# A two-layer gated cross-attention and mixture-of-experts kernel: dispatch by a slot table and row gathers, vectors loaded as rows, expert loads spread, two root rounds, an addition put behind another

## The chip, the cores and the metric

The kernel runs on one core of one Trainium2 chip, as one program with one launch. The metric is the device time of an execution in microseconds. An execution's time is a little more than the span that the profile shows, from the first to the last instruction.

## The reference, cut to what matters

The stream `x` has 16 sequences of 112 rows of 256 numbers, `ctx` 16 of 375 rows. All is fp32. `xattn` of layer 0 has layer norms before and after, and a mask on the keys; that of layer 1 takes the keys as they are and mixes its result with its input.

```
x = x + tanh(g_xattn[0]) * xattn_0(layernorm(x), ctx, mask)
x = x + tanh(g_ffn[0])   * ffn_0(layernorm(x))
x = x + tanh(g_xattn[1]) * xattn_1(layernorm(x), ctx)
x = x + tanh(g_ffn[1])   * ffn_1(layernorm(x))

ffn_0(n): e = argmax(n @ router); s = sigmoid(score of e)        # 8 experts, F = 704
          (silu((s*n) @ w1[e]) * ((s*n) @ w3[e])) @ w2[e]
        + (silu(n @ ws1) * (n @ ws3)) @ ws2                      # shared expert
ffn_1(n): two best of 8 experts, F = 512, weights from a softmax of their two scores,
          each (silu(n @ W3[e]) * (n @ W1[e])) @ W2[e], plus a shared expert of the same form
```

## The kernel before

Five instruction streams are written out by hand, one for each engine; semaphores alone order them. The work goes through these stages: setup, attention of layer 0, its shared expert, its routed experts, then the same for layer 1, and the last sums.

*Setup.* Six vectors of 256 numbers are loaded as columns (`col`, L645), one number a partition in two columns, from ScalarE's queue. TensorE turns the weights of q and k (L869), folds the vectors in (L877 to L895), and ScalarE copies the products. GpSimd loads eleven small inputs. SyncE's queue loads `ctx` and `x`, and ScalarE's queue the mask.

*Attention* is a software pipeline of 25 rounds, written out without a loop. In round i the engines work on different sequences: VectorE takes statistics of sequence i+4, normalizes x of i+3 (L1303), reads the scores of i (L1245), divides the result of i-2 (L1366), and, in layer 0, updates x of i-3 (L1312). Reciprocal roots for all statistics of a round are found on VectorE by three rounds of Newton's method (`newton`, nine small instructions, L1224 to L1229, one placed between each two of the other instructions). GpSimd adds an offset vector to the x of sequence i+3 (L1661) once that sequence is normalized. ScalarE makes the normalized rows of i-4 (L750), copies what TensorE turns, and stores these rows to `xn_rows` in HBM (L703). In layer 0 it also issues the loads of seven experts, one at each of the rounds 0, 2, 5, 7, 9, 11, 13, and GpSimd fills a table `dispatched` in HBM with zeros in rounds 1 to 3. TensorE computes scores (L929), turns rows (L941 to L981, L1025) and the router's scores (L994). Loads of `ctx` wait for a free buffer.

*Shared expert.* 448 rows are a group; there are four. TensorE makes gate and up products (L1076) a chunk of 128 features at a time, and the product back (L1061) one chunk behind. ScalarE takes silu. For group 0 it also copies up, and GpSimd multiplies the two (`shared_middles`, L1672); for later groups VectorE multiplies (`middles`, L1515), in a hardware loop. VectorE adds a group's result to x (`results`, L1522), and the next group's products back wait for that. In layer 1 the fourth group runs after the routed experts.

*Dispatch.* VectorE works out, during group 0, each row's place in a list sorted by expert (`dispatch`, L1402 to L1500), each expert padded to a multiple of 128 places. Then SyncE loads the normalized rows back from HBM four sequences at a time (L568), GpSimd multiplies them by the gate in layer 0 (L1710), puts the row's number behind each row as a 257th value, and scatters 112 rows at a time into `dispatched` (`four`, L1714): 16 scatters in layer 0, 32 in layer 1. The eighth expert of layer 0 is loaded after them, since the dispatch tables lie where it goes.

*Routed experts.* Places are worked off in tiles of 128: 21 in layer 0, 35 in layer 1. SyncE loads a tile from `dispatched` (L590, a ring of four), TensorE turns it (L1108), makes gate and up (L1124), turns the product (L1147) and makes the product back (L1139) with the weights of the tile's expert, whose number it reads into a register. VectorE copies the result out (L1545), and GpSimd scatters its rows to `returned` by the numbers in column 257 (L1733). Tiles 0 to 3 and the last ones are written out; those between run in a hardware loop of four (`run_tiles`).

*End.* `back` loads the rows of `returned`, two to a token, VectorE adds them with their weights (L1588, L1591), and SyncE stores.

## Time and profile before

| what | us |
|---|---|
| three runs | 953.60, 955.27, 955.74; median 955.27 |
| the profiled execution | 956.97 |
| its span | 955.2 |

| stage | from to, us | TensorE busy, us | VectorE busy, us | granted clock |
|---|---|---|---|---|
| setup | 0 to 42 | 23.15 | 16.94 | 1.00 |
| attention 0, until the loads settle | 42 to 75 | 30.23 | 23.87 | 1.00 |
| attention 0, the rest | 75 to 172 | 78.08 | 87.75 | 0.91 |
| shared 0, groups 1 and 2 | 205 to 263 | 58.00 | 10.14 | 1.00 |
| routed 0 | 298 to 485 | 184.13 | 40.92 | 0.98 |
| attention 1 | 505 to 622 | 107.52 | 84.54 | 0.97 |
| shared 1, group 2, and the wait for rows | 664 to 702 | 21.49 | 5.81 | 0.84 |
| routed 1 | 702 to 924 | 212.99 | 38.49 | 0.95 and 1.00 |
| end | 924 to 955 | 20.17 | 18.38 | 0.91 |

The profile shows one execution. The granted clock is that of TensorE, as a share of full speed. Where an engine's busy time fills a stage, that engine sets its length; where none does, the time lies in waits.

### The profile page before, as it was taken

The numbers are of one execution on the slowest core, as the hardware profiler recorded it, in microseconds if no ns is written. First come the engines' busy times: TensorE is split into PE (matmuls) and PEld (weight loads), VectorE is DVE, ScalarE is ACT, GpSimd is POOL, SyncE is SP. The second block draws the span as 40 slices with busy tenths as digits, with TensorE's granted clock in tenths as the row PEclk, the third lists the DMA queues.
The fourth block names the chain that finished last, engine by engine and source line by source line (L and its number), as shares of the span: only waits on it lengthen the run. The fifth ranks groups of instructions, "written<-read, shape, count | busy, mean of one in ns | idle before, by whom it ended". The sixth has DMA issues, their size and how long they took to land.

```text
span 955.2 us, 13752 instructions
## 1 busy us (share of the span) xinstructions
PE 849.0 (89%) x3810; PEld 587.4 (61%) x3811; DVE 376.6 (39%) x1482; ACT 287.9 (30%) x685; POOL 181.9 (19%) x236
## 2 busy tenths in 40 slices
PE   2997996799998999999959999789659999999995
PEld 2786885455554676776747888556425555555553
DVE  1688998511111222222247776762101111111117
ACT  0476773230111122121215455332112222222221
POOL 3031110146600011110121100016511111111121
PEclk9998998799998999999979999889969999999998
DMA  6498763102361011001245474214411111111117
GB/s 161 133 283 245 256 208 128 48 11 77 113 200 56 23 34 31 30 28 33 87 114 187 158 249 152 97 44 116 135 42 44 40 39 44 44 44 39 44 51 208
DMA packets 64848, 97.34 MB, mean 102 GB/s; under 512 B 9152, under 2 KB 44224, under 8 KB 64800
## 3 DMA queue, kind: packets, MB, share of 16 engines
q1 hardware_dynamic: 33632, 43.99, 16.3%
q10 hardware_dynamic: 23600, 31.71, 10.0%
q0 software_dynamic: 7568, 21.05, 6.8%
q8 instruction: 23, 0.38, 0.2%
q14 instruction: 25, 0.20, 0.1%
HBM read 70.96 MB, written 25.76 MB: 101 GB/s over the span
## 4 chain that ended last, share of the span: by engine, by line
PE 70%; DVE 10%; DMA 9%; issue 6%; ACT 2%; POOL 1%; ACTq 1%; SPq 1%; DVEq 0%; POOLq 0%
PE ps L1124 24%; PE ps L1139 12%; PE ps L1076 10%; PE ps L1061 5%; PE ps L1147 3%; PE ps L929 3%; PE ps L1012 2%; PE ps L981 2%; PE ps L1006 2%; DMA work<-in_ctx_dram 2%; DMA fixed<-in_L_xattn_ln_a_g_dram 2%; PE ps L1108 1%; PE ps L959 1%; DMA dispatched<-work,ints 1%; POOL dispatched L1714 1%
## 5 line engine op out<-in xcount | busy, mean ns | idle before, releaser
L1124 PE MATMUL ps<-expert_weights,work 128*128 x616 | 235.4, 531 | 6.7 <-issue 6.4
L1124 PEld LDWEIGHTS ps<-expert_weights,work 128*128 128x128 f32 x616 | 114.1, 193 | 96.9 <-issue 66.0
L1555 DVE TENSOR_TENSOR work<-work,ps 128x352 f32<-128x352 f32 (+1 forms) x77 | 46.0, 597 | 252.8 <-PE ps L1124 195.9
L1733 POOL DMA_INDIRECT returned<-work x56 | 53.8, 961 | 403.1 <-DVE work L1545 403.1
L1139 PE MATMUL ps<-expert_weights,work 128*128 x532 | 128.2, 383 | 1.6 <-ACT work L838 1.6
L1139 PEld LDWEIGHTS ps<-expert_weights,work 128*128 128x128 f32 x532 | 99.1, 190 | 39.3 <-issue 25.3
L838 ACT COPY work<-ps 128x512 f32<-128x512 f32 x56 | 32.8, 585 | 213.3 <-PE ps L1147 213.3
L1076 PE MATMUL ps<-xn_turned,work 128*128 (+3 forms) x192 | 79.1, 560 | 0.4 <-ACT fixed L763 0.4
L831 ACT ACTIVATE work<-ps 128x352 f32<-128x352 f32 (+1 forms) x77 | 40.4, 524 | 100.1 <-PE ps L1124 100.1
L1661 POOL TENSOR_TENSOR x_stream<-x_stream,layer_constants 112x256 f32<-112x256 f32 x32 | 24.9, 779 | 193.6 <-DVE expert_weights L1303 171.7
L1545 DVE COPY work<-ps 128x256 f32<-128x256 f32 x56 | 23.8, 424 | 84.0 <-PE ps L1139 84.0
L1076 PEld LDWEIGHTS ps<-xn_turned,work 128*128 128x128 f32 (+1 forms) x192 | 35.4, 188 | 34.9 <-issue 34.2
L1076 PE MATMUL ps<-xn_turned,expert_weights 128*128 128x448 f32 (+1 forms) x128 | 52.3, 558 | 1.2 <-DVE work L1545 0.8
L1061 PE MATMUL ps<-work 128*112 128x256 f32 (+1 forms) x192 | 45.9, 383 | 0.7 <-DVE expert_weights L1441 0.7
L1061 PEld LDWEIGHTS ps<-work 128*112 128x112 f32 (+1 forms) x192 | 33.1, 176 | 16.5 <-issue 10.5
L1147 PE MATMUL ps<-fixed,work 128*128 128x128 f32 (+1 forms) x266 | 39.4, 277 | 1.5 <-DVE work L1555 1.5
L1108 PE MATMUL ps<-fixed,work 128*128 128x128 f32 x112 | 22.5, 285 | 20.4 <-DMA work<-dispatched 19.3
L1076 PEld LDWEIGHTS ps<-xn_turned,expert_weights 128*128 128x128 f32 x128 | 25.1, 198 | 22.8 <-issue 22.1
L1147 PEld LDWEIGHTS ps<-fixed,work 128*128 128x128 f32 (+1 forms) x266 | 30.2, 139 | 12.9 <-issue 6.6
L1012 PE MATMUL ps<-expert_weights,layer_constants 128*128 128x112 f32 x256 | 36.2, 287 | 1.5 <-ACT expert_weights L696 1.5
L1012 PEld LDWEIGHTS ps<-expert_weights,layer_constants 128*128 128x128 f32 x256 | 34.2, 201 | 3.6 <-issue 1.6
L1515 DVE TENSOR_TENSOR work<-layer_constants,ps 128x448 f32<-128x448 f32 (+1 forms) x18 | 11.2, 620 | 61.5 <-PE ps L1076 55.8
(253 smaller groups left out, 1219.0 us busy)
## 6 DMA issues: line engine op xcount, KB each, us to landing
expert_weights<-in_L_ffn_W_dram ACTq DMA_DIRECT2D x24, 512.0 KB, 4.7
work<-in_ctx_dram SPq DMA_DIRECT2D x32, 336.0 KB
expert_weights<-in_L_ffn_w_eDF_dram ACTq DMA_DIRECT2D x14, 704.0 KB, 5.6
work<-dispatched SPq DMA_DIRECT2D x56, 128.5 KB, 2.0
expert_weights<-in_L_ffn_w_eFD_dram ACTq DMA_DIRECT2D x7, 640.0 KB, 7.2
dispatched<-work POOLq DMA_DIRECT2D x1, 4480.0 KB, 26.4
xn_rows<-expert_weights ACTq DMA_DIRECT2D x32, 112.0 KB, 2.3
work<-xn_rows SPq DMA_DIRECT2D x32, 112.0 KB, 2.4
```

The source lines that it names most:

```text
L831: nc.scalar.activation(m.silu[:, h * l.FH:(h + 1) * l.FH], ps[:, h, 0:l.FH], ACT.Silu).then_inc(m.rsilu_ready.sem, 1)
L838: nc.scalar.copy(m.midT[:, 0:C1], ps[:, 5, :].rearrange("p (c t) -> p c t", c=C1)).then_inc(m.midT_a.sem, 1)
L929: ins = mm(ps[0:T, 4, 0:S], a.qT[:, v % 2, k], a.kT[:, v % 2, k], start=(k == 0), stop=(k == KD - 1))
L1012: ins = mm(ps[:, 3, h * T:(h + 1) * T], w[:, k, h * P:(h + 1) * P], a.tT[:, k], start=(k == 0), stop=(k == KD - 1))
L1061: ins = mm(ps[0:T, 4 + j, 0:D], m.midT_s[0:r, c, j * T:(j + 1) * T], m.ws_back[0:r, c], start=(c == 0), stop=(c == l.FC - 1))
L1076: ins = mm(ps[0:r, up_bank, 0:GN], m.ws_gu[:, half, k, c * P:c * P + r], xnT[:, k, bass.ds(g * GN, GN)], start=(k == 0), stop=(k == KD - 1))
L1108: ins = nc.tensor.transpose(ps[:, 4, k * P:(k + 1) * P], m.g[:, u, k * P:(k + 1) * P], ident)
L1124: ins = mm(ps[:, 2 * half + h, 0:l.FH], m.gT[:, u % 2, k], w.rearrange("p a f -> p (a f)"), start=(k == 0), stop=(k == KD - 1))
L1139: ins = mm(ps[:, 7, 0:D], m.midT[0:r, c], w, start=(c == 0), stop=(c == l.FC - 1))
L1147: ins = nc.tensor.transpose(ps[0:r, 5 + c // C1, (c % C1) * P:(c % C1 + 1) * P], m.mid[:, c * P:c * P + r], ident)
L1555: v_.tensor_tensor(m.mid[:, h * l.FH:(h + 1) * l.FH], m.silu[:, h * l.FH:(h + 1) * l.FH], ps[:, 2 + h, 0:l.FH], ALU.mult).then_inc(m.rmid_ ...
L1733: g_.indirect_dma_start(out=yg[l.n][:, :], out_offset=bass.IndirectOffsetOnAxis(ap=m.g[:, u, D:ROW].bitcast(I32), axis=0), in_=m.yo[:, u % ...
```

## The change

The table `dispatched` goes away, with its zero fill, its scatters and its loads. VectorE's dispatch goes on instead: for each row it makes a one-hot vector of its column in its tile (`ohc`, 128 wide) and one of its tile, times its number (`tab`; in layer 0 times its gate as well). TensorE multiplies the two over all rows, behind group 1 of the shared expert (`table`), so that each place of each tile holds the number of its row; VectorE turns that into `slot_token`, `slot_dest` and in layer 0 `gslot` (`slots`). GpSimd gathers a tile's rows straight from `xn_rows` and scatters by `slot_dest`. The gate is applied in the routed stage as the scale of silu and a factor of the product. GpSimd multiplies for group 1 too. Hardware loops over groups and tiles are written out. Vectors are loaded as rows and turned by TensorE. Layer 0 loads four experts during attention, three in shared group 0, and the eighth when the slots are ready. Newton's method has two rounds with adjusted constants. In layer 0 the offset addition of round i waits until x of i-3 is updated.

```diff
+LOADS = ({3: 0, 6: 1, 9: 2, 12: 3}, {0: 0, 2: 1, 5: 2, 7: 3, 9: 4, 11: 5, 13: 6, 15: 7})
...
         def run_tiles(eng, l, body, first):
-            for i in range(first, 4):
-                body(i, i % 4)
-            with eng.Fori(4, l.loop_hi - 3, 4) as r:
-                for u in range(4):
-                    body(r + u, u)
-            for i in range(l.loop_hi, l.tiles + 1):
+            for i in range(first, l.tiles + 1):
                 body(i, i % 4)
...
-                src = yg[1][bass.ds(j * (2 * T), 2 * T), :].rearrange("(t k) d -> t k d", k=2)
+                src = yg[1][0:2 * NB * T, :].rearrange("(k n) d -> n k d", k=2)[bass.ds(j * T, T)]
...
-            act.dma_start(a0.mask_i[0:NB], mask).then_inc(a0.mask_all.sem, 16)
-            act.dma_start(a0.Wq_r, Wq.rearrange("(k p) e -> p k e", p=P)).then_inc(a0.consts_in.sem, 16)
-            for dst, v in ((bt_c, ln_t_b), (ba_c, ln_a_b), (bq_c, bq), (bk_c, bk), (gt_c, ln_t_g), (ga_c, ln_a_g)):
-                col(dst, v)
+            for r, v in enumerate((ln_t_b, ln_a_b, bq, bk, ln_t_g, ln_a_g)):
+                act.dma_start(a0.vrow[r:r + 1], v.unsqueeze(0)).then_inc(vectors_in, 16)
...
+                        if l.n == 0 and g == 0 and c in (1, 3, 5):
+                            load_expert(act, l, 4 * (4 + c // 2), m.weights_in)
...
+            def table(l):
+                m = B[l.n]
+                pe.wait_ge(m.tab_ready.sem, m.tab_ready.at(1))
+                n, cols = NB * l.K, (2 - l.n) * l.tiles
+                for j in range(n):
+                    ins = mm(ps[:, 2, 0:cols], m.ohc[0:T, j], m.tab[0:T, j], start=(j == 0), stop=(j == n - 1))
+                ins.then_inc(m.tab_done.sem, 1)
...
+                            if g == 2 and c == 0 and half == 1:
+                                pe.wait_ge(m.tab_read.sem, m.tab_read.at(1))
...
-                    group(0)
-                    with pe.Fori(1, l.early) as g:
+                    for g in range(l.early):
                         group(g)
+                        if g == 1:
+                            table(l)
...
-                            v_.scalar_tensor_tensor(rstd[:, w1, :] if n == 8 else guess, newt, 1.5, guess,
+                            v_.scalar_tensor_tensor(rstd[:, w1, :] if n == 5 else guess, newt, ROOT[n // 3][1], guess,
...
-                    newton(6)
...
-                    newton(7)
...
-                    newton(8)
...
+                v_.tensor_tensor(m.oht[0:T], per_slot(m.posf[0:T], l.tiles), per_row(m.padz[0:T], l.tiles), ALU.is_ge
+                                 ).then_inc(own.sem, own.one())
...
+                v_.tensor_reduce(m.tlf[0:T], m.oht[0:T], AX_X, ALU.add).then_inc(own.sem, own.one())
...
+                v_.tensor_tensor(m.oht[0:T], per_slot(m.tlf[0:T], l.tiles), per_row(m.tile_no[0:T], l.tiles), ALU.is_equal
+                                 ).then_inc(own.sem, own.one())
+                v_.tensor_tensor(m.ohc[0:T], per_slot(m.pmf[0:T], P), per_row(m.colf[0:T], P), ALU.is_equal
+                                 ).then_inc(own.sem, own.one())
...
+                v_.tensor_tensor(m.tab[0:T, :, 0:l.tiles], m.oht[0:T], per_slot(m.dest[0:T], l.tiles), ALU.mult
+                                 ).then_inc(m.tab_ready.sem, 1)
...
                 results(0)
-                with dve.Fori(1, l.early) as g:
+                slots(l)
+                results(1)
+                for g in range(2, l.early):
                     middles(g)
                     results(g)
...
+                        if l.n == 0 and i >= 3:
+                            pool.wait_ge(a.x_done.sem, a.x_done.at(i - 2))
                         g_.tensor_tensor(tile_of(xs, b), tile_of(xs, b), offset[0:T], ALU.add
                                          ).then_inc(a.xb_ready.sem, 1)
...
+                def gather(i):
+                    if i >= l.tiles:
+                        return
+                    if i >= 4:
+                        pool.wait_ge(m.gturn_done.sem, m.gturn_done.at(i - 3))
+                        pool.nop(nofuse=True)
+                    g_.indirect_dma_start(out=m.g[i % 4], out_offset=None, in_=rows,
+                                          in_offset=bass.IndirectOffsetOnAxis(ap=slot_token[:, i:i + 1], axis=0)
+                                          ).then_inc(g_in[i % 4].sem, 16)
+                for i in range(4):
+                    gather(i)
+                for i in range(l.tiles):
+                    gather(i + 4)
+                    pool.wait_ge(m.y_ready.sem, m.y_ready.at(i + 1))
```

## Rows read from the trace of the kernel before

**Rows 1.** The chain that ended last: start, length, what held it.

```profile
4.42 14.67 DMA fixed<-in_L_xattn_ln_a_g_dram
...
137.91 11.50 DMA xn_rows<-expert_weights
```

**Rows 2.** Timeline of VectorE in attention 0: start, length, instruction.

```profile
97.27 0.15 DVE L1285 RECIPROCAL fixed<-fixed 112x1 f32<-112x1 f32 x1
...
97.53 0.48 DVE L1366 SCALAR_TENSOR_TENSOR expert_weights<-ps,fixed,layer_constants 112x256 f32<-112x256 f32 x1
...
99.48 0.83 DVE L1312 SCALAR_TENSOR_TENSOR x_stream<-expert_weights,fixed,x_stream 112x256 f32<-112x256 f32 x1
...
106.72 0.83 DVE L1312 SCALAR_TENSOR_TENSOR x_stream<-expert_weights,fixed,x_stream 112x256 f32<-112x256 f32 x1
```

**Rows 3.** Timeline of TensorE in attention 0; in brackets idle time before.

```profile
85.91 1.43 PE L929 MATMUL ps<-work,expert_weights 128*112 128x375 f32 x4
...
92.41 1.43 PE L929 MATMUL ps<-work,expert_weights 128*112 128x375 f32 x4
...
150.24 0.38 PE L941 MATMUL ps<-fixed,expert_weights 112*128 112x112 f32 x2 [2.90 <-ACT expert_weights L750]
```

**Rows 4.** VectorE's waits from 42 to 175: total, times, longest.

```profile
DVE fixed L1269 <- DMA work<-in_ctx_dram: 3.8, 1, 3.8
```

**Rows 5.** Timeline of TensorE in shared and routed stages of layer 1.

```profile
653.23 1.89 PE L1061 MATMUL ps<-expert_weights 128*112 128x256 f32 x8
...
701.76 0.66 PE L1108 MATMUL ps<-fixed,work 128*128 128x128 f32 x2 [16.51 <-DMA work<-dispatched]
...
711.00 3.70 PE L1124 MATMUL ps<-expert_weights,work 128*128 x8 [0.18 <-issue]
...
723.10 3.69 PE L1124 MATMUL ps<-expert_weights,work 128*128 x8 [0.21 <-issue]
...
729.50 0.69 PE L1124 MATMUL ps<-expert_weights,work 128*128 x1 [0.32 <-issue]
...
904.46 3.70 PE L1124 MATMUL ps<-expert_weights,work 128*128 x8
```

**Rows 6.** TensorE's waits over the span: total, times, longest.

```profile
PE ps L1124 <- issue: 6.4, 18, 0.6
```

**Rows 7.** DMA issues from 0 to 40: size, us from issue to landing.

```profile
xn_turned<-in_mask_BxS_ik_dram ACTq DMA_DIRECT2D x1, 23.4 KB, 2.4
...
fixed<-in_L_xattn_w_b_dram POOLq DMA_DIRECT2D x1, 1.0 KB, 8.9
```

**Rows 8.** Timeline of TensorE in setup.

```profile
5.88 1.97 PE L869 MATMUL ps<-fixed,xn_turned 128*128 128x128 f32 x8 [5.88 <-DMA xn_turned<-in_L_xattn_Wq_dram]
```

**Rows 9.** Timeline of GpSimd in attention 0.

```profile
99.14 0.90 POOL L1661 TENSOR_TENSOR x_stream<-x_stream,layer_constants 112x256 f32<-112x256 f32 x1 [6.33 <-DVE expert_weights L1303]
```

**Rows 10.** Timeline of VectorE, a root instruction in attention 0's last round.

```profile
170.45 0.17 DVE L1224 SCALAR_TENSOR_TENSOR fixed<-fixed 128x6 f32<-128x6 f32 x1
```

**Rows 11.** Timeline of TensorE, the router's product and the next line.

```profile
83.91 0.47 PE L994 MATMUL ps<-fixed,xn_turned 128*112 128x8 f32 x4
84.23 1.12 PE L1012 MATMUL ps<-expert_weights,layer_constants 128*128 128x112 f32 x8
```

**Rows 12.** Timeline of VectorE in layer 1's dispatch and last early result.

```profile
641.01 0.29 DVE L1488 TENSOR_REDUCE work<-work 112x16 f32<-112x128 f32 x1
...
641.54 0.45 DVE L1494 TENSOR_TENSOR work<-work 112x280 f32<-112x280 f32 x1
...
642.51 0.18 DVE L1500 TENSOR_SCALAR ints<-work 112x35 int32<-112x35 f32 x1
...
685.40 1.66 DVE L1522 SCALAR_TENSOR_TENSOR x_stream<-ps,fixed,x_stream 112x256 f32 x4 [2.88 <-PE ps L1061]
```

**Rows 13.** DMA issues over the span: size, us to landing.

```profile
work<-returned SPq DMA_DIRECT2D x16, 224.0 KB, 3.3
...
returned<-work POOLq DMA_INDIRECT x56, 2.4
```

More of the change, by code:

```diff
@@ L37 @@
 BIG = 3.0e38
-ROW = D + 1
 GT = 4
@@ L321, in flamingo @@
                 m.fin = R[:, 1024:3072].rearrange("p (a b c) -> p a b c", a=4, b=2)
-            sar = Arena(*spare[0]) if l.n == 0 else Arena((R, 0, 7936))
-            m.rows = sar.take(8, ROW)
-            m.sel, m.eq, m.oh0, m.oh1, m.both, m.acc, m.acc2 = (sar.take(NB, E) for _ in range(7))
-            m.tot, m.rank = sar.take(NB, E), sar.take(NB, E)
+            sar = Arena(*spare[0]) if l.n == 0 else Arena((R, 0, 7936), (W, used1, used1 + 4096))
+            m.ohc = sar.take(NB * l.K, P)
+            m.tab = sar.take(NB * l.K, (2 - l.n) * l.tiles)
+            m.oht = m.tab[:, :, 0:l.tiles] if l.n == 0 else sar.take(NB * l.K, l.tiles)
+            early = m.ohc.rearrange("p n c -> p (n c)")
+            (m.sel, m.eq, m.oh0, m.oh1, m.both, m.acc, m.acc2, m.tot, m.rank) = (
+                early[:, j * NB * E:(j + 1) * NB * E].rearrange("p (b e) -> p b e", e=E) for j in range(9))
             m.mx = sar.take(NB)
@@ L545, in attention @@
                         y_load(b)
-                    for b in range(KV1 // 2, KV1):
+                    for b in range(3, KV1):
                         ctx_load(l, b)
@@ L810, in shared @@
                 gates(l)
-                with act.Fori(1, l.early) as g:
+                for g in range(1, l.early):
                     group(g)
@@ L1650, in body @@
                 def body(i, u):
-                    if l.n == 0 and isinstance(i, int) and i in (1, 2, 3):
-                        part = l.tiles // 3
-                        zero_rows(l, zero, (i - 1) * part, i * part)
                     b = i + 3
@@ L1725, in routed @@
+                for g in range(2):
+                    shared_middles(l, g, g * l.FC)
+                pool.wait_ge(m.slots_ready.sem, m.slots_ready.at(1))
             def routed(l):
```

311 lines of the change are left out of this document (143 added, 168 removed).

## The prediction

> **What bounds the kernel now.** TensorE works almost without a gap in the shared and the routed stages, so time is to be found in the few places where it waits. I read the chain of waits first, then who waited for whom, then the timelines there. There are six places. At the start the chain sits 14.67 us on the last of six column loads of 1 KB each [rows 1]; TensorE has nothing to do meanwhile. In attention of layer 0 VectorE has no idle time and its rounds are 7.24 us apart (from one x update to the next) [rows 2], while TensorE, when it alone sets the pace, needs 6.50 [rows 3]; in addition VectorE waited 3.8 us once for a ctx load [rows 4] and TensorE 2.90 us for ScalarE [rows 3], which stood behind a store that took 11.50 us [rows 1]. Both fall where the zero fill and seven expert loads run together. After the last round of each attention stage the root chain on VectorE alone sets the pace. In layer 1 TensorE then stands 16.51 us before the first routed tile, because the rows that GpSimd scatters come back late [rows 5]. Last, the routed tiles of layer 1 are 6.25 us apart in the loop, against 6.05 in the tiles that are written out ahead of it [rows 5]; "issue" gaps at the first product add up to 6.4 us [rows 6].
>
> **The change part by part.** The sum is made against the profiled execution, 956.97 us with a span of 955.2; the median of the runs shown is 955.27, 0.2% below it.
>
> *Vectors as rows.* Six loads of one contiguous KB each take the place of the column loads, and two small transposes and a copy follow. The first vector product, which comes at 4.42 + 14.67 = 19.1 now [rows 1], needs: the last issue, at 4.42 now [rows 1] and about 3.4 without the two other loads ahead of it on the queue; a landing, between the 2.4 us of the 23 KB mask rows and the 8.9 of the slowest of the slow small loads [rows 7]; two transposes and a copy, about 0.5; and eight weight transposes, 1.97 [rows 8]. I take a landing of 3.6, nearer to the mask, since it is rows too: 3.4 + 3.6 + 0.5 + 2.0 = 9.5, so **-9.6**; the bounds are 8.3 (-10.8) and 14.8 (-4.3). What could be late next is the tanh on ScalarE, which waits for eleven small loads; the slowest lands 8.9 us after its issue [rows 7], and the shorter chain needs it at about 21.
>
> *Attention of layer 0.* The offset addition on GpSimd now waits until the x update of the same round is done. Today it starts at 99.14 and takes 0.90, and the x update at 99.48 lasts 0.83 [rows 2, 9]; the update of the same size at 97.53 takes 0.48 [rows 2]. Behind the update stand statistics that read one input. I take the update back to 0.48: -0.35 a round. The wait is GpSimd's only; nothing but the next addition is queued behind it, and its result is wanted six rounds later. Of the three root instructions that go away, two stand in the shadow of other instructions' results; between the reciprocal at 97.27 and the update that needs it at 97.53 [rows 2] one is on the path: -0.12 (from 0 to three times 0.17). A round comes to 6.77, still above TensorE's 6.50. For the nine rounds that VectorE sets, 9 x 0.47 = **-4.2** (bounds -1.1, if the addition stretches something else as much, and -6.7, if TensorE sets the pace). The zero fill and three of seven expert loads leave the stage: the 3.8 us for ctx and the 2.90 for the store go, **-6.7** (0 if other transfers keep them). In the last four rounds each root instruction waits for the one before, 0.17 each [rows 10]: 4 x 3 x 0.17 = **-2.0**. The three loads moved to the first shared group cost ScalarE's queue some 2 us each behind a copy; the next activation there is due 3 us later, and if that cover is gone a group waits about 1 us.
>
> *Shared stage of layer 0.* The table is 16 products of 112 rows by 128 one-hot columns with 42 columns moved. In this precision each is two loads and two passes. Nearest are the router's products: four passes start 0.32 us apart from the next line, 0.080 each, and last 0.47, 0.118 each [rows 11]. At 0.09 the 32 passes cost **+2.9** (2.6 to 3.8). VectorE reads the table in four small instructions while the first product of the next group runs; with the second group's products on GpSimd I put **+0.4** for both (0 to 2). VectorE's longer dispatch ends far ahead of the table here.
>
> *Layer 1's setup and attention.* TensorE sets the steady rounds, so shorter roots bring nothing in them. The first round and the last four do have the chain bare: 5 x 0.51 = **-2.5**.
>
> *Shared stage and dispatch of layer 1.* The rows before show no one-hot comparison of this size. An instruction over 112x128 takes 0.29, one over 112x280 0.45 [rows 12], so 1.05 ns for each further element. VectorE's list ends at 642.51 + 0.18 = 642.7 [rows 12]; 1.0 of casts goes away, and three 1,120-element comparisons or products and a sum (1.33 each), one of 4,096 (4.45) and two small ones come: 10.4. It ends near 652.1. Behind it are four reads of the first group's results, 1.66 in all [rows 12]: 653.8, and TensorE wants them at 653.23 [rows 5]. That is 0.6 late, and two more small instructions of GpSimd stand ahead of the list, so I take **+1.0** (0 to 3). The table here is 32 products, 64 passes: **+5.8** (5.2 to 7.6), and again +0.4. Against this the wait goes away. Results of the last early group are read at 685.40 + 1.66 = 687.1 [rows 12], before which no tile may start; the first transpose is now at 701.76 [rows 5]. Gathers are asked for right after the table, one group ahead, and are hidden by that group. **-14.6**.
>
> Here a rule of the Trainium skill speaks against the change. What the rows show: the offset addition and the x update, each with two inputs in SBUF, both lengthen when they meet (0.90 and 0.83) [rows 2, 9]. The page GPSIMD Engine Reference, section Specifications, says that GpSimd's SBUF interface is contended by VectorE instructions with two SBUF inputs. The trace agrees, at that place. By it the new comparisons could hold GpSimd's chunk products up in the same window; that is a rival below, priced from the rows.
>
> *Routed stages.* Layer 0's tiles run dense in the loop as well as ahead of it, and I count nothing for them; the gate as a factor of the activation adds no instruction. GpSimd now has a gather and a scatter a tile where it had a scatter, and has time for both. In layer 1 the 28 tiles of the loop span 904.46 - 729.50 = 174.96, 6.25 each; the two whole tiles from 711.00 to 723.10 take 6.05 each [rows 5]. Straight code throughout: 28 x 0.2 = **-5.6** (bounds 0, and -7 if all the issue gaps of [rows 6] go).
>
> *End.* The reload of returned rows reads 224 pieces of 1 KB where it read 112 of 2 KB; a load takes 3.3 us [rows 13], twelve follow in a ring of four. **+0.5** (0 to 3).
>
> Sum: -9.6 - 4.2 - 6.7 - 2.0 + 3.3 - 2.5 + 7.2 - 14.6 - 5.6 + 0.5 = -34.2. From 956.97 that is 922.8, and 1.7 less against the median: **921 us**.
>
> **Rivals.** *Cheaper than counted.* TensorE sets the rounds of layer 0 at 6.50 (-2.4), vectors land like the mask (-1.2), layer 1's reads are in time (-1.0), all issue gaps go (-1.4) and passes cost 0.08 (-0.9), perhaps with a clock that falls less often: 921 - 7 = 914, or a little less. For it: each is read from a row; against: not all at once.
>
> *The additions weigh more.* By contention the 4.45 us comparison holds one chunk product in layer 1 and VectorE and GpSimd pass the delay on: +4.5, time 925.5 alone. With passes at 0.118 (+2.7) and a landing of 6 us (+2.4) it is 931. For it: the 0.83 of the x update. Against: the long comparison would run from about 646 to 651, by my sum, between the last product of one group and the first of the next.
>
> *Gathers exposed, and slower than before.* If a tile's gather isn't there when its transposes come, TensorE waits up to the 2.4 us that an indirect transfer takes to land [rows 13]; 56 times that is 134 us, time 1055. It decides from 34.2 / 56 = 0.6 us exposed for each tile. Against: a buffer is free as soon as its tile is transposed, and the request goes out about three tiles, 18 us, ahead; POOL's wait for a finished tile stands between two requests and keeps that distance.
>
> *It does not do it.* The stalls at the start and in attention reappear behind other loads (-9.6 and -6.7 lost): 937.
>
> **How the numbers follow.** Forecast 0.58, cheaper 0.20, heavier 0.14, stalls reappear 0.03, gathers exposed 0.04, the rest (no difference) 0.01. The range reaches from the cheaper case's outer side, 906, to just short of reappearing stalls, 935; that holds the bounds of the single terms when a few go one way together. What this measurement can tell from no change is about 0.2%, 2 us. Faster 0.94, same 0.02, slower 0.04.
>
> **What would show it.** The first vector product near 9.5 us; x updates of 0.48 and rounds near 6.8 us in layer 0; no ctx wait; 32 and 64 table passes at 0.09 with at most a short stall behind; the first layer 1 transpose some 2 us behind the last read; tiles of layer 1 near 6.05. The prediction is wrong if TensorE waits for gathered rows, if the reads of layer 1's first group come more than 3 us late, or if rounds stay above 7.

## The result and the profile after

The changed kernel takes 926.1 us (median of four runs, 923.92 to 927.16) against 954.43 for the kernel before: 0.9703 of it, 95% interval 0.9675 to 0.9732. A second measurement gave 925.99 against 955.34, 0.9688 (0.9669 to 0.9707). The forecast was 921, the range 906 to 935. The profiled execution took 926.34 with a span of 924.5, 30.6 less than the 956.97 against which the sum was made; the sum had promised 34.2. By stages, each counted from TensorE's first product to the first one of the next stage:

| stretch | before | after | difference | predicted |
|---|---|---|---|---|
| start to first scores | 42.63 | 29.62 | -13.0 | -9.6 |
| attention 0, from the first scores | 132.69 | 121.48 | -11.2 | -12.9 |
| shared stage 0 | 123.20 | 127.17 | +4.0 | +3.3 |
| routed tiles 0, setup 1 | 196.22 | 196.14 | -0.1 | 0 |
| attention 1 | 129.62 | 130.37 | +0.8 | -2.5 |
| shared stage 1, to the first transpose | 77.40 | 77.33 | -0.1 | -7.4 |
| routed tiles 1 | 223.81 | 210.17 | -13.6 | -5.6 |
| last shared group, end | 29.63 | 32.22 | +2.6 | +0.5 |

So the sum is right to 3.6 us, and four of its terms are off by more than 3: the 7.3 us that shared stage 1 fell short of stand against 8.0 that the routed tiles behind it gained beyond the forecast. That the sum came out is luck to this extent. At the start some 2 us, and at the start of attention 1 3.3 us, also change from run to run with the moment at which TensorE's clock rises (below).

TensorE's first product with a vector before, then its timeline after, from the start to the tail of attention 0, the rounds behind the last scores (start, length, instruction; idle time before it in brackets):

```profile
19.14 3.57 PE L877 MATMUL ps<-fixed,xn_turned 128*128 128x1 f32 x16 [11.28 <-DMA fixed<-in_L_xattn_ln_a_g_dram]
```

```profile
8.36 3.41 PE L851 MATMUL ps<-fixed,xn_turned 128*128 128x1 f32 x16
...
15.63 0.58 PE L866 MATMUL ps<-fixed,xn_turned 128*128 128x1 f32 x4
...
131.02 0.38 PE L915 MATMUL ps<-fixed,expert_weights 112*128 112x112 f32 x2 [1.16 <-ACT expert_weights L713]
131.24 1.76 PE L946 MATMUL ps<-layer_constants,expert_weights 128*112 128x256 f32 x4
132.79 2.45 PE L955 MATMUL ps<-expert_weights,work 125*128 125x112 f32 x12
```

The vector product comes at 8.36, not 19.14. The 2.90 of [rows 3] is gone; a wait of 1.16 stands one round later. The two groups behind it took 1.03 and 1.49 in the round before, here 1.7 more, at a granted clock of about 0.6. They took as long behind the wait of before, at a clock that also fell there:

```profile
150.46 1.65 PE L972 MATMUL ps<-layer_constants,expert_weights 128*112 128x256 f32 x4
151.90 2.56 PE L981 MATMUL ps<-expert_weights,work 125*128 125x112 f32 x12
```

So this dip is no difference between the two kernels.

VectorE and GpSimd in a round of attention 0, after:

```profile
66.60 0.48 DVE L1291 SCALAR_TENSOR_TENSOR x_stream<-expert_weights,fixed,x_stream 112x256 f32<-112x256 f32 x1
...
73.41 0.48 DVE L1291 SCALAR_TENSOR_TENSOR x_stream<-expert_weights,fixed,x_stream 112x256 f32<-112x256 f32 x1
```

```profile
67.23 0.72 POOL L1689 TENSOR_TENSOR x_stream<-x_stream,layer_constants 112x256 f32<-112x256 f32 x1 [6.09 <-DVE x_stream L1291]
```

The update takes 0.48 where [rows 2] show 0.83, the addition 0.72 where [rows 9] show 0.90, and the rounds are 6.81 apart.

TensorE in shared stage 1 and the first steady routed tiles, after:

```profile
635.68 1.95 PE L1043 MATMUL ps<-expert_weights 128*112 128x256 f32 x8 [1.73 <-DVE x_stream L1560]
...
649.08 9.57 PE L1016 MATMUL ps<-work 112*128 112x35 f32 x64
658.46 8.94 PE L1060 MATMUL ps<-xn_turned,expert_weights 128*128 128x448 f32 x16
...
682.11 0.41 PE L1093 MATMUL ps<-fixed,work 128*128 128x128 f32 x2 [1.80 <-issue]
...
696.99 3.60 PE L1109 MATMUL ps<-expert_weights,work 128*128 x8
...
702.81 3.60 PE L1109 MATMUL ps<-expert_weights,work 128*128 x8
```

The wait of 16.51 in [rows 5] is gone. But the table takes 9.4 us to the start of the next product, and the next group's first sixteen passes take 8.94 (6.18 in the group before it). The tiles are 5.82 apart. Stretches of the same stage (from and to, length, TensorE's busy time and instructions, granted clock, DMA share and GB/s):

```profile
649.00:652.00 3.00, 3.00 (x29) 1.00 0.00 0
652.00:655.00 3.00, 3.00 (x23) 0.77 0.00 0
655.00:658.40 3.40, 3.40 (x18) 0.50 0.00 0
658.50:662.50 4.00, 4.00 (x7) 0.50 0.11 30
```

The clock goes from 2.4 to 1.2 GHz while the table's products run, and passes go from 0.10 to 0.19 us each; the next products pay for it too.

VectorE there (an instruction over 112x1120, the long comparison, a second one over 112x1120, the reads of the first group's results), and GpSimd:

```profile
625.98 1.33 DVE L1500 TENSOR_TENSOR work<-work 112x1120 f32<-112x1120 f32 x1
627.22 4.42 DVE L1502 TENSOR_TENSOR work<-work 112x4096 f32<-112x4096 f32 x1
631.68 2.28 DVE L1511 TENSOR_TENSOR work<-work 112x1120 f32<-112x1120 f32 x1
633.88 1.65 DVE L1560 SCALAR_TENSOR_TENSOR x_stream<-ps,fixed,x_stream 112x256 f32<-112x256 f32 x4
```

```profile
631.65 1.13 POOL L1700 TENSOR_TENSOR expert_weights<-expert_weights 128x448 f32<-128x448 f32 x1 [5.75 <-ACT expert_weights L765]
```

The comparison takes 4.42, priced at 4.45 from [rows 12]. The instruction behind it takes 2.28, where the one of the same size ahead of it took 1.33, as priced: it began 0.03 us after a product of GpSimd, and both have two inputs in SBUF. These 0.95 us stand ahead of the reads that TensorE waits for (1.73). One run bears it out, that of the offset addition below, where this instruction happened to begin first.

### The profile page after: what moved, and what is told of

It is laid out like the page before. It is cut to its first block, busy times and chain, and to the rows that moved or that the text cites. A ratio compares the mean times of both kernels' runs of the same rounds, so it can differ in the third digit from the quotient of the medians.

```text
span 924.5 us, 12859 instructions
## 1 busy us (share of the span) xinstructions
PE 858.2 (93%) x3908; PEld 600.5 (65%) x3908; DVE 368.9 (40%) x1361; ACT 293.3 (32%) x693; POOL 173.7 (19%) x202
## 4 chain that ended last, share of the span: by engine, by line
PE 72%; DVE 7%; issue 3%; DMA 1%; ACT 1%; SPq 0%; DVEq 0%; POOL 0%; ACTq 0%; POOLq 0%
PE ps L1109 24%; PE ps L1124 13%; PE ps L1060 12%; PE ps L1043 6%; PE ps L1132 4%; PE ps L903 2%; PE ps L980 2%; PE ps L986 2%; PE ps L955 2%; PE ps L1093 1%; PE ps L1016 1%; DMA work<-returned 1%; PE ps L933 1%; PE ps L946 1%; PE ps L999 1%
## 5 line engine op out<-in xcount | busy, mean ns | idle before, releaser
L1741 POOL DMA_INDIRECT returned<-work,ints x56 | 55.2, 986 | 281.1 <-PE ps L1093 224.6
L1060 PE MATMUL ps<-xn_turned,work 128*128 128x448 f32 (+1 forms) x192 | 79.8, 564 | 0.4 <-ACT fixed L726 0.4
L1600 DVE TENSOR_TENSOR work<-work,ps 128x512 f32<-128x512 f32 x35 | 24.1, 688 | 134.8 <-PE ps L1109 134.8
L1732 POOL DMA_INDIRECT work<-xn_rows,ints x51 | 49.6, 972 | 109.6 <-PE ps L1093 76.0
L1597 DVE SCALAR_TENSOR_TENSOR work<-ps,work 128x352 f32<-128x352 f32 x42 | 24.5, 584 | 88.4 <-ACT work L799 66.9
L1060 PE MATMUL ps<-xn_turned,expert_weights 128*128 128x448 f32 x128 | 55.2, 583 | 1.2 <-DVE work L1585 0.8
L760 ACT ACTIVATE layer_constants<-ps 128x448 f32<-128x448 f32 (+1 forms) x24 | 13.0, 543 | 80.9 <-PE ps L1060 80.9
```

What stands on the lines that cost most here:

```text
L1060: ins = mm(ps[0:r, up_bank, 0:GN], m.ws_gu[:, half, k, c * P:c * P + r], xnT[:, k, bass.ds(g * GN, GN)], start=(k == 0), stop=(k == KD - 1))
L1597: v_.scalar_tensor_tensor(mid, ps[:, 2 + h, 0:l.FH], m.gslot[:, bass.ds(i, 1)], silu, ALU.mult, ALU.mult).then_inc(m.rmid_ready.sem, 1)
L1600: v_.tensor_tensor(mid, silu, ps[:, 2 + h, 0:l.FH], ALU.mult).then_inc(m.rmid_ready.sem, 1)
L1732: g_.indirect_dma_start(out=m.g[i % 4], out_offset=None, in_=rows, in_offset=bass.IndirectOffsetOnAxis(ap=slot_token[:, i:i + 1], axis=0)) ...
L1741: g_.indirect_dma_start(out=yg[l.n][:, :], out_offset=bass.IndirectOffsetOnAxis(ap=slot_dest[:, i:i + 1], axis=0), in_=m.yo[:, i % 2], in_ ...
```

## The experiments

Each is the changed kernel with one edit (of long ones a part is shown), and is read by stages: whole times of one kernel differ by up to 11 us from run to run. Where a kernel ran once, its whole time was 927.45 (loop on TensorE alone), 923.49 (first results ahead), 920.38 (more columns), 916.14 (16 bits), 933.26 (columns), 923.72 (seven loads) and 929.0 (three root rounds).

### The loop

For layer 1, on TensorE, ScalarE and VectorE in the first run and on TensorE alone in the second:

```diff
-            for i in range(first, l.tiles + 1):
+            for i in range(first, 4):
+                body(i, i % 4)
+            with eng.Fori(4, l.loop_hi - 3, 4) as r:
+                for u in range(4):
+                    body(r + u, u)
+            for i in range(l.loop_hi, l.tiles + 1):
                 body(i, i % 4)
```

> The changed kernel with the layer 1 routed tiles in a loop of four again on TensorE, ScalarE and VectorE; nothing else differs. The changed kernel's tiles come 5.82 us apart there, those of the kernel before 6.25 in its loop. Theory A, the loop's register-addressed code costs the whole difference: tiles at 6.25, 28 x 0.43 = 12.0 us more, near 938. Theory B, the loop costs only the 0.2 us a tile that the prediction took, and the rest came from something else that was changed (rows in other places, gathers in place of a scatter): tiles at 6.02, 5.6 us more, near 932. Theory C, the loop costs nothing: 926.

> As the run with the loop on three engines, but only TensorE loops over the layer 1 tiles; ScalarE and VectorE keep straight code. If TensorE's own instruction stream is what the loop slows (theory A1), the tiles are as far apart as with all three in the loop, 6.25. If it is the other two engines whose copies come late (theory A2), tiles stay at 5.82.

Measured: the routed stage of layer 1 takes 212.86 with the loop on three engines and 211.98 with it on TensorE alone, against 210.17: 2.7 and 1.8 us, 0.1 and 0.06 a tile. One tile in four takes 6.08 to 6.24 in the first of them, the others 5.81 to 5.92. (The median of the first is 924.02 us.) No theory hits: the loop costs half of what the prediction took, and some 11 us of the 13.6 come from elsewhere. The loops that GpSimd and SyncE had before were not put back.

### When a tile's rows land

In the trace of before, a tile's scatter on GpSimd, the load that waited for it, and the transposes of the loaded tile, four tiles on:

```profile
762.09 0.96 POOL L1733 DMA_INDIRECT returned<-work  x1 [6.13 <-DVE work L1545]
```

```profile
764.66 0.33 SPq L590 DMA_DIRECT2D work<-dispatched  x1
```

```profile
766.82 0.38 PE L1108 MATMUL ps<-fixed,work 128*128 128x128 f32 x2
767.78 0.69 PE L1124 MATMUL ps<-expert_weights,work 128*128 x1 [0.57 <-issue]
```

With the load's 2.0 us the rows are there at 766.66, 0.16 ahead of the transposes, and an "issue" gap follows. A load that landed 0.9 ahead was followed by none. The other tiles bear it out: from the fifth on, whenever rows landed less than 0.85 us ahead of the transposes, the first product behind them began 0.9 to 1.2 us after the landing, and otherwise 0.22 to 0.26 us after the transposes' start. Beyond 0.22 a tile, TensorE loses 10.2 us of the stage at this place before, 0.3 after, and 2.1 with the loop put back on three engines. After, the gather lands 2.7 later and is wanted at 795.67:

```profile
786.32 0.97 POOL L1732 DMA_INDIRECT work<-xn_rows,ints  x1 [0.30 <-issue]
```

The edit puts the old order back for layer 1:

```diff
                 for i in range(l.tiles):
-                    gather(i + 4)
+                    if l.n == 0:
+                        gather(i + 4)
...
                                           in_=m.yo[:, i % 2], in_offset=None).then_inc(yscat[i % 4].sem, 16)
+                    if l.n == 1 and i + 4 < l.tiles:
+                        pool.wait_ge(yscat[i % 4].sem, yscat[i % 4].at(16 * (i // 4 + 1)))
+                        gather(i + 4)
```

> The changed kernel, but in the routed tiles of layer 1 GpSimd asks for the rows of tile i + 4 only when the scatter of tile i has landed, as the kernel before loaded them; in the changed kernel they are asked for as soon as the buffer has been transposed. Loops don't explain the 5.82 against 6.25 (a loop of four cost 0.1 a tile in the runs before). Theory: before, a ring of four closed through scatter, load and transposes: a load landed 4.6 us after its scatter had started, 0.2 to 0.9 ahead of the transposes that wanted it. Here the scatter lands after about 2.6, the gather takes 0.3 + 2.8 more, 5.7 in all, and the transposes want it at 4.83: the ring sets the pace with (20.1 + 5.7) / 4 = 6.45 a tile, some 28 x 0.6 = 17 us more, near 941. Rival: TensorE's pace has nothing to do with when rows land, tiles stay at 5.82 and the time at 924.

Measured: 966.2 us, 1.012 of before (1.0066 to 1.0174) and far over the 941 that was expected; the routed stage takes 250.27, some 1.2 us a tile more, not 0.6.

```profile
788.82 0.99 POOL L1742 DMA_INDIRECT returned<-work,ints  x1 [2.86 <-DVE work L1585]
792.43 0.97 POOL L1732 DMA_INDIRECT work<-xn_rows,ints  x1 [2.62 <-DMA returned<-work,ints]
```

```profile
795.16 0.44 PE L1093 MATMUL ps<-fixed,work 128*128 128x128 f32 x2 [0.39 <-DMA work<-xn_rows,ints]
796.02 3.69 PE L1109 MATMUL ps<-expert_weights,work 128*128 x8 [0.42 <-issue]
```

From scatter to transposes it is 6.3 rather than 5.7, and the "issue" gaps come back with the waits for rows (16 waits, 15.1 us): 25 gaps, 10.0 us, where the changed kernel has none between 690 and 880. So the order of scatter and fetch is enough to bring the gaps back, and with the landings of before it points to the ring of four as what set the pace there. Why the cost was twice the estimate was not taken apart: each gap also lengthens the ring's other part, and the granted clock fell to 0.91 to 0.94 in some stretches. That the gaps are TensorE reading the tile's expert number behind the wait fits the 0.9 to 1.2 us, but wasn't tried by itself.

### The first results ahead of the long comparison

```diff
+                if l.n == 1:
+                    dve.wait_ge(m.shared_done.sem, m.shared_done.at(1))
+                    for j in range(GT):
+                        xt = tile_of(xs, j)
+                        v_.scalar_tensor_tensor(xt, ps[0:T, 4 + j, 0:D], tanh_g[0:T, 3:4], xt, ALU.mult, ALU.add
+                                                ).then_inc(m.shared_read.sem, 1)
                 v_.tensor_tensor(m.ohc[0:T], per_slot(m.pmf[0:T], P), per_row(m.colf[0:T], P), ALU.is_equal
...
-                results(0)
+                if l.n == 0:
+                    results(0)
```

> The changed kernel, but in layer 1 VectorE reads the first shared group's results before the 112 x 4,096 comparison of its dispatch instead of behind the whole list. Theory: the 1.73 us for which TensorE waits at the second group's first back product goes away and nothing else moves, since the table is wanted only at 649 and the list would end near 635.5: first transpose of the routed tiles 1.7 us earlier after the start of the shared stage (75.6 in place of 77.3). Rival: the stall moves, because VectorE now waits for the group to end and the table or the GpSimd products come late: 77.3 or more.

Measured: the stage takes 74.98 (77.33). TensorE's wait for these reads is gone, but another of 1.06 takes its place:

```profile
636.27 0.90 PE L1043 MATMUL ps<-expert_weights 128*112 128x256 f32 x3 [1.06 <-POOL expert_weights L1707]
```

```profile
632.92 3.30 POOL L1707 TENSOR_TENSOR expert_weights<-expert_weights 128x448 f32<-128x448 f32 x1 [5.75 <-ACT expert_weights L765]
```

The product of GpSimd that meets the comparison (now from 630.82 to 635.24) takes 3.30 instead of 1.13. Of the 2.35 gained, 0.67 is the difference of the two waits, and only that is the edit's; the rest is the table's and the next products', 16.5 in place of 18.2, which vary as much from run to run without an edit (16.48 in the run of the next section).

### The offset addition set free

```diff
-                        if l.n == 0 and i >= 3:
-                            pool.wait_ge(a.x_done.sem, a.x_done.at(i - 2))
```

> The changed kernel without the wait that holds the offset addition of GpSimd behind the x update; attention of layer 0 only. Theory: the two instructions, each with two inputs in SBUF, meet again, the x update goes from 0.48 to about 0.83 and the addition from 0.73 to about 0.90; rounds go from 6.81 to about 7.16, some 3.2 us more over nine rounds. Rival: the x update was long for another reason (the traffic of zero fill and loads that the change also took away), so it stays near 0.48, rounds stay at 6.81 and the time at 926.

Measured, the x update's row (shortest, median, longest, ns):

```profile
L1291 DVE SCALAR_TENSOR_TENSOR x_stream<-expert_weights,fixed,x_stream x9: 828/833/837, 65.6 to 121.9; 112x256 f32<-112x256 f32 x9
```

0.83 again, the addition 0.90, rounds 7.16: the theory to the hundredth. (Attention 0 grew by 6.7; 3.9 of it lies in its first two rounds, before this wait applies, where products run at the lower clock's length: the second scores take 2.71, 1.43 in the changed kernel. The median, 922.15 of 918.75 to 929.59, can't show 3 us.)

By chance this run also shows the other place where the two engines meet. In layer 1's dispatch the instruction behind the long comparison began ahead of GpSimd's product here, not behind it:

```profile
639.15 1.32 DVE L1511 TENSOR_TENSOR work<-work 112x1120 f32<-112x1120 f32 x1
```

```profile
639.41 2.05 POOL L1698 TENSOR_TENSOR expert_weights<-expert_weights 128x448 f32<-128x448 f32 x1 [6.04 <-ACT expert_weights L765]
```

Now GpSimd's product is the longer one, 2.05 for 1.13, and TensorE's wait for the reads is 0.77 where it was 1.73 in the changed kernel.

### The table: more columns, and 16 bits

```diff
-                    ins = mm(ps[:, 2, 0:cols], m.ohc[0:T, j], m.tab[0:T, j], start=(j == 0), stop=(j == n - 1))
+                        ins = mm(ps[:, 2, 0:P], m.ohc[0:T, j], m.tabw[0:T, j * cols:j * cols + P],
+                                 start=(j == 0), stop=(j == n - 1))
```

> The changed kernel, but in layer 1 each product of the table moves 128 columns in place of 35; the further columns hold neighbouring rows of the table and their results are not used. In the changed kernel the 64 passes take 9.4 us and the next group's first sixteen products 8.9 in place of 6.2, at a granted clock that falls from 1.0 to 0.5 on the way. Theory: the clock falls because TensorE moves so little; with 128 columns a pass takes about 0.11 (as in the tiles' transposes of 128 x 128), 64 of them 7.0, the clock stays at 1.0, and the next products take 6.2: 13.2 in place of 18.3, 5 us less. Rival: each pass waits for its weight load of 112 x 128, the clock falls all the same, and the two together stay at 18 or grow.

Measured: moving 3.7 times the columns takes less time. TensorE, and two stretches of the table (columns as above):

```profile
651.19 7.31 PE L1021 MATMUL ps<-work 112*128 112x128 f32 x64
658.33 6.18 PE L1066 MATMUL ps<-xn_turned,expert_weights 128*128 128x448 f32 x16
```

```profile
651.00:654.00 3.00, 3.00 (x28) 1.00 0.00 0
654.00:658.00 4.00, 4.00 (x39) 1.00 0.00 0
```

The clock stays at 2.4 GHz, a pass takes 0.112, and table and next products take 13.2 in place of 18.2; the stage 72.32. One execution shows it, but the ten profiles with 35 columns lie at 16.5 to 18.2. The theory's numbers come out and the rival's don't: at the higher clock the weight loads don't ask for more than 0.112 a pass.

```diff
+                m.ohc = early[:, 0:NB * l.K * P // 2].bitcast(BF16).rearrange("p (n c) -> p n c", c=P)
...
+                    v_.tensor_scalar(m.tab[0:T, :, 0:l.tiles], m.oht[0:T], m.one[0:T], None, ALU.mult
+                                     ).then_inc(own.sem, own.one())
+                    dve.wait_ge(own.sem, own.total())
+                    v_.tensor_tensor(m.tab[0:T, :, l.tiles:2 * l.tiles], m.oht[0:T], per_slot(m.blk[0:T], l.tiles),
+                                     ALU.mult).then_inc(m.tab_ready.sem, 1)
```

> The changed kernel, but in layer 1 the table's operands are in 16 bits: the one-hot rows, and a table of 70 columns, 35 with the row within its batch and 35 with the batch and choice, whose sum after a factor of 112 is the destination; both parts are exact. Each product is then one load and one pass in place of two. Theory: 32 passes at 0.10 to 0.15, 3.2 to 4.8, end before the clock has fallen far, and the next group's first products take between 6.2 and 7.9: 9.4 to 12.7 in place of 18.3, so 6 to 9 us less, near 918. Rival: a 16-bit product takes as long as the two passes did, and the two together stay near 18; the longer list of VectorE (one more instruction over 1,120 elements, and two small ones behind the table) then adds up to 1 us.

Measured: the stage takes 68.90, 8.4 less.

```profile
637.60 3.64 PE L1050 MATMUL ps<-expert_weights 128*112 128x256 f32 x8 [2.51 <-DVE x_stream L1585]
...
652.68 1.24 PE L1023 MATMUL ps<-work 112*128 112x70 bf16 x32
653.76 6.35 PE L1067 MATMUL ps<-xn_turned,expert_weights 128*128 128x448 f32 x16
```

The 32 products take 1.08, 0.034 each, far under the 0.10 that was expected. VectorE's list has one instruction more, of 1.70; the next one, which met no GpSimd product here, took 1.33 for 2.28, so the list ends 0.8 later and the wait behind it went from 1.73 to 2.51. The Trainium skill, page TensorE: Matmul & The Clock Gate, section Weight-path perf modes — Fast Weight Load (FWL) and DoubleRow, says that a faster weight load serves 128 weights of any type but FP32. The trace agrees in direction: 0.034 a product in 16 bits, 0.10 and more a pass in 32. How much of that is the load and how much the pass, no run here separates.

### Columns again

```diff
-                act.dma_start(a0.vrow[r:r + 1], v.unsqueeze(0)).then_inc(vectors_in, 16)
+                act.dma_start(vec.rearrange("p k r -> p r k")[:, r], v.rearrange("(k p) -> p k", p=P),
+                              allow_slow_non_contiguous=True).then_inc(vectors_in, 16)
...
```

> The changed kernel with the six vectors loaded as columns again, straight into their places on ScalarE's queue; mask and Wq stay on SyncE's. Theory: the column loads themselves are slow to land, so the first product with a vector comes at about 18 (3.4 + 14.7) in place of 8.4, and the first scores near 40 in place of 29.6, so the time 9 to 12 us longer, 935 to 938. Rival: they landed late because of the two loads ahead of them and of the zero fill beside them; then the product comes at 10 to 12 and the time is at most 4 us longer.

Measured:

```profile
14.78 0.37 PE L844 MATMUL ps<-fixed,xn_turned 128*128 128x1 f32 x1 [6.67 <-DMA fixed<-in_L_xattn_ln_a_g_dram]
```

The vector product comes at 14.78: of the 10.8 us between 19.14 and 8.36, 6.4 are the rows' and 4.4 belong to the loads taken off this queue and the traffic beside them. Both theories have a part. The first scores come 8.4 later (38.05), since the small products behind take longer as well: 0.85 to 0.99 per four, as before, where the changed kernel has 0.58. That is not the columns' doing. Six of the twelve profiles with vectors as rows have these long products too, here the run with seven loads:

```profile
15.65 0.99 PE L864 MATMUL ps<-fixed,xn_turned 128*128 128x1 f32 x4
```

The first scores come at 30.9 to 31.7 in these six and at 28.4 to 30.7 in the others, so some 2 us of the 8.4 change from run to run. The granted clock reads 1.00 at the products of either length. But four passes of a later line (L990) take 0.77 at a reading of 0.50 in the changed kernel (at 24.14) and 0.46 at 1.00 (at 40.07), and the same four take 0.77 under a reading of 1.00 in this run (at 32.57). By their lengths TensorE was at 1.2 GHz there; the reading of 1.00 ahead of the first change that a trace records, that of setup in the table of before too, is not to be relied on.

### Seven expert loads in attention

```diff
-LOADS = ({3: 0, 6: 1, 9: 2, 12: 3}, {0: 0, 2: 1, 5: 2, 7: 3, 9: 4, 11: 5, 13: 6, 15: 7})
+LOADS = ({0: 0, 2: 1, 5: 2, 7: 3, 9: 4, 11: 5, 13: 6}, {0: 0, 2: 1, 5: 2, 7: 3, 9: 4, 11: 5, 13: 6, 15: 7})
...
-                        if l.n == 0 and g == 0 and c in (1, 3, 5):
-                            load_expert(act, l, 4 * (4 + c // 2), m.weights_in)
```

> The changed kernel with the seven expert loads of layer 0 back in the rounds of attention where the kernel before had them (none in the shared stage); the zero fill stays away. Theory: the loads crowd the ctx loads and the stores of rows: the waits of 3.8 for ctx and 2.9 for the store come back in whole or in part, so attention of layer 0 (121.5 from the first scores on) grows by 3 to 7 us. Rival: it was the zero fill of 5.4 MB that crowded them; then attention stays within 1 us of 121.5.

Measured: attention 0 takes 122.50, 1.0 more. VectorE waits for no ctx load, so the seven loads alone don't cause that wait of 3.8. It ended at 73.77 before, while the zero fill was under way (from 49.83 to 78.52), and went with the fill; the fill wasn't put back by itself. ScalarE's wait is back, where it stood before the change (there the store ahead of it began 59 us after the fill's end):

```profile
130.50 0.38 PE L913 MATMUL ps<-fixed,expert_weights 112*128 112x112 f32 x2 [2.65 <-ACT expert_weights L713]
```

The tail from the last scores takes 27.30, 1.2 more: what moving the loads is worth in this stage, as far as one execution shows (the clock fell at another place of the tail here). Shared stage 0 takes 0.65 less without them, so little of it is kept.

### Three root rounds

```diff
...
+                    newton(6)
...
+                    newton(7)
                     if has(i - 2):
                         final(i - 2, (u - 2) % 4)
+                    newton(8)
...
```

> The changed kernel with three rounds of the root, the constants of before. By the prediction's steps, undone: rounds of layer 0 from 6.81 to 6.93, 9 x 0.12 = 1.1; the last four rounds of layer 0 12 x 0.17 = 2.0 longer, and in layer 1 the first round and the last four 5 x 0.51 = 2.5 longer: 5.6 in all, near 930. Rival: the instructions lie in the shadow of others, rounds stay at 6.81 and only the two tails grow, 3 to 4.5 in all.

Measured: eight rounds of attention 0, from x update to x update, take 55.3 us, 6.91 each, against 54.5 and 6.81: 0.10 a round, as the prediction had it (0.12).

```profile
53.86 0.48 DVE L1294 SCALAR_TENSOR_TENSOR x_stream<-expert_weights,fixed,x_stream 112x256 f32<-112x256 f32 x1
...
109.18 0.48 DVE L1294 SCALAR_TENSOR_TENSOR x_stream<-expert_weights,fixed,x_stream 112x256 f32<-112x256 f32 x1
```

From the first to the last scores it is 96.84 against 95.33. The tail from the last scores takes 27.77 against 26.15 in layer 0 (1.6, expected 2.0) and 22.24 against 19.84 in layer 1 (2.4). Right, but for one thing: attention 1 as a whole is 0.45 shorter here. From its start to its first scores it takes 8.3 to 8.8 in four of the fourteen profiles (before, this one, the loop on three engines, the seven loads) and 11.62 in the others (after, twice, among them). The granted clock shows it, in the changed kernel and in the run with seven loads:

```profile
474.41:480.00 5.59, 5.16 (x19) 0.50 0.91 233
480.00:486.00 6.00, 5.52 (x23) 0.50 0.08 22
```

```profile
476.05:481.65 5.60, 5.16 (x23) 0.57 0.96 236
481.65:487.65 6.00, 5.04 (x33) 1.00 0.38 86
```

### All together

16-bit tables in both layers (in layer 0 the gate as three parts), the reads ahead of the comparison, the comparison behind two of GpSimd's products, the two returned rows of a token side by side again. Two of the edits:

```diff
+                    dve.wait_ge(m.mid_ready.sem, m.mid_ready.at(l.FC + 2))
                 v_.tensor_tensor(m.ohc[0:T], per_slot(m.pmf[0:T], P), per_row(m.colf[0:T], P), ALU.is_equal
...
-                src = yg[1][0:2 * NB * T, :].rearrange("(k n) d -> n k d", k=2)[bass.ds(j * T, T)]
+                src = yg[1][bass.ds(j * (2 * T), 2 * T), :].rearrange("(t k) d -> t k d", k=2)
```

> The changed kernel with what the runs before point to, together: 16-bit tables in both layers (in layer 0 one pass of 105 columns a product, the gate as three 16-bit parts whose sum is exact); in layer 1 the first group's results are read ahead of the 112 x 4,096 comparison, which then waits until GpSimd has done the second group's first two chunk products, so that the two don't meet; and the two returned rows of a token lie side by side again, so that a reload reads 2 KB pieces. Expected against the changed kernel: layer 0's table 0.6 to 1.0 in place of 3.6 and the next products 6.3 in place of 7.95 (-4.3); layer 1 like the 16-bit run, 68.9 in place of 77.3 (-8.4), and 2.3 to 4 less for the stall of 2.51 and the slow products behind it; the end -1. In all -16 to -18: near 908. Rival: the later list of VectorE brings the table late in layer 1 (wanted near 647), or the reads and the gate's splitting cost more than they free; then it comes to 916 or more.

> The changed kernel once more, for a median on the same chip as the version with everything: 922 to 927. Stage by stage within 1 us of its first profile, but for the two places where the granted clock rose at another moment from run to run: the start of layer 1's attention (127.4 to 130.4 in the runs so far) and the table of layer 1.

Measured on one chip: 905.82 against 925.99 for the changed kernel and 955.34 for the one before, 0.9484 of that (0.9467 to 0.9502); 20.2 us less than the changed kernel, where 16 to 18 were expected. Shared stage 0 takes 122.93 (127.17), stage 1 64.20 (77.33), the end 30.57 (32.22, and 31.35 in the second profile of the changed kernel). TensorE, table of layer 0, then stage 1:

```profile
211.90 0.96 PE L1025 MATMUL ps<-expert_weights 112*128 112x105 bf16 x16
212.70 6.61 PE L1069 MATMUL ps<-xn_turned,work 128*128 128x448 f32 x16
...
629.60 1.89 PE L1052 MATMUL ps<-expert_weights 128*112 128x256 f32 x8
```

The back product at 629.60 waits for nothing.

## Why the sum was right and four of its terms were not

**Vectors as rows, -9.6.** Right in kind: product at 8.36 for 9.5, so 10.8 us earlier. Some 1.9 of the other 2.2 are small products that ran at the higher clock in this profile. They do so in six of the twelve profiles with vectors as rows and not in the other six: luck of the run, not the change's.

**Attention 0, -12.9.** Rounds of 6.81 for 6.77; the cause, two instructions that meet, is shown by the run that lets them meet. The parts add up: undone one at a time, the wait costs 0.35 a round and the roots 0.10, and the rounds went from 7.24 to 6.81. The ctx wait went as forecast. But the prediction put that wait and ScalarE's down to fill and loads together; the store that ScalarE stood behind came 59 us after the fill, and the loads alone bring it back. What lacks is in the tail, 3.3 shorter where 2.0 + 2.9 were summed. A wait of 1.16 stayed, so 1.7 of the 2.9 went, and the roots gave 1.6 of 2.0 by the run with three rounds: 3.3 together. The clock's dip was there before too, with the same lengths.

**Shared stage 0, +3.3.** Measured 4.0. Passes took 0.113, not 0.09, and the next products 7.95 at a clock that fell (6.28 for a group's first sixteen passes before), which the term left out.

**Attention 1, -2.5.** The tail gave 2.4. The late rise of the clock at the start took 3.3 back. Ten of the thirteen profiles with the change have the late rise; of the kernel before there is one profile, with the early one. That looks like luck of the run, but one profile of before can't show that it isn't the change.

**Shared stage 1, +7.2 and -14.6.** The wait went whole: the first transpose stands right behind the last reads, at 682.11, 1.80 after TensorE's last product (16.51 before). The step that failed is the price of the 64 passes, 5.8 (5.2 to 7.6). It took the router's pass as its price and left out that the clock could fall. The table cost 9.4, and 2.7 more in the next products, 12.1 in all. The late reads cost 1.73 for 1.0: 0.95 of it is the instruction over 112x1120 that met GpSimd's product, and 0.77 was left in the run where it wasn't held. The forecast's clock rival had the sign the wrong way: a clock "that falls less often".

**Routed tiles 1, -5.6.** The step that failed is "Straight code throughout: 28 x 0.2". The gaps were put down to the loop; the loop is 2.7. 9.9 of the 13.6 us lay between transposes and first product, at rows that had only just landed: the ring of four by the trace of before and the run with late gathers. Gathers that wait for no scatter opened it. [Rows 5 and 6] could have told: a tile ahead of the loop has a gap of 0.21 too, and 18 gaps are more than a loop of seven turns has.

**End, +0.5.** +2.6 in this profile and in the run with late gathers, 0.7 to 1.7 in the ten others that have this end; +0.9 where a token's rows lie side by side again. So the smaller pieces may cost less than this spread, and their share isn't shown.

The rival of exposed gathers was worked out rightly in what decides it: rows are asked for 9.3 us ahead, not 18, yet land 6.6 ahead. The rival of additions that weigh more was there, but small and the other way round: the long comparison ended at 631.64, GpSimd's product began at 631.65, and VectorE's next instruction, not GpSimd, was held, for 0.95 us. The Trainium skill, page GPSIMD Engine Reference, section Specifications, whose rule the prediction drew on, says that VectorE instructions with two SBUF inputs contend with GpSimd. The trace agrees at each of these meetings (2.28 for 1.33 here, 3.30 for 1.13 where the comparison came first).

## What to carry to other kernels

A gap called "issue" isn't the loop's until a loop has been put in or taken out: follow first when the data of that step landed, and write down how far ahead. A row of products that move few columns is priced with a fall of the clock and with the products behind it (12.1 us here for 5.8), or its values are first split into parts that 16 bits hold exactly. Where two engines may hold each other, ask which of them starts first. A sum that comes right proves none of its terms; compare by stages, and over several profiles.

## What the runs showed of the hardware that was not expected

64 passes of 112 x 128 weights with 35 columns took 9.4 us, and with 128 columns 7.1: with the few columns the granted clock fell from 1.00 to 0.50 on the way. 32 such products in 16 bits took 1.08. A VectorE comparison of 4.42 held a GpSimd product up for 2.2 us; where GpSimd's product began 0.03 us ahead, it held a VectorE instruction of 1.33 up for 0.95, and where it began 0.26 behind, it was itself 0.9 longer. TensorE's first product came 0.9 to 1.2 us after the landing of rows that landed less than 0.85 us ahead of the transposes. The clock's rise at the start of attention 1 came at two moments, 3 us apart, in profiles of kernels that do not differ there.
